# The last stage of a fused two-layer kernel: norms tile by tile, output stored from the normed rows, residual loads by tile, a wait of its own for the encoder's weights

### What does this kernel compute?

```python
x = x + _L1_xattn_ref(ctx_1024, ctx_1024, _layernorm(x), mask, ...)      # sampled attention; its Wo product is in the last stage
x = x + _L1_ffn_ref(_layernorm(x), ...)

def _L1_ffn_ref(inputs, W_enc, b_enc, W_s2c, b_s2c, Wr, br, W1, b1, W2, b2, W_c2s, b_c2s, W_dec, b_dec, ln_g, ln_b):
    enc = sigmoid(inputs @ W_enc + b_enc)                  # 512 -> 1024
    cont = enc @ W_s2c + b_s2c                             # 1024 -> 64
    gate = top-2 of softmax(cont @ Wr + br), normalised    # 8 experts
    h = relu(cont @ W1[e] + b1[e]);  y = h @ W2[e] + b2[e]   # 64 -> 512 -> 64, every expert
    dec = sigmoid(sum_e gate[e] * y[e] @ W_c2s + b_c2s) @ W_dec + b_dec   # 64 -> 1024 -> 512
    return layernorm(dec) * ln_g + ln_b
```

### What was edited?

Both norms are now interleaved by tile: a tile's statistics follow the addition of the tile behind it. Each tile gets its own signal after the norm, and TensorE turns tile by tile. The output is written to `ln` instead of `acc` and stored by tile, so that the residual of the next group is loaded into `acc` tile by tile, behind each store's issue. The one later input that comes from memory (group 2) goes to `he`, once the experts of the group before have read it. Among the weights the encoder's come before W1 and are waited for alone; the split of W1 moves behind the first norm on VectorE and into the encoder on ScalarE.

```diff
     def load_ca(g):
-        sp.dma_start(ln[:, 0:TILES[g], :], cs[:, tiles(g), :]).then_inc(ca_in, 16)
+        sp.dma_start((he if g else ln)[:, 0:TILES[g], :], cs[:, tiles(g), :]).then_inc(ca_in, 16)
-    def load_acc(g):
-        sp.dma_start(acc[:, 0:TILES[g], :], xs[:, tiles(g), :]).then_inc(acc_in, 16)
+    def load_acc(g, n):
+        sp.dma_start(acc[:, n, :], xs[:, FIRST[g] + n, :]).then_inc(acc_in[n], 16)
...
-        sp.dma_start(dst, src, ...).then_inc(wo_in if i < 2 else w_in, 16)
+        sp.dma_start(dst, src, ...).then_inc(wo_in if i < 2 else we_in if i < 4 else w_in, 16)
         if i == 1:
-            load_acc(0)
+            for n in range(TILES[0]):
+                load_acc(0, n)
+        if i == 3:
             for r in (0, MM):
                 ...                                      # loads of W1 into he
     for g in range(NG):
-        sp.wait_ge(out_done, g + 1)
-        sp.dma_start(od[:, tiles(g), :], acc[:, 0:TILES[g], :]).then_inc(stored, 16)
         if g + 1 < NG and FIRST[g + 1] < OLD:
+            sp.wait_ge(he_used, (g + 1) * STEPS)
             load_ca(g + 1)
-        sp.wait_ge(stored, 16 * (g + 1))
-        if g + 1 < NG:
-            load_acc(g + 1)
+        for n in range(TILES[g]):
+            sp.wait_ge(out_done, DONE[g] + n + 1)
+            sp.dma_start(od[:, FIRST[g] + n, :], ln[:, n, :]).then_inc(stored, 16)
+            if g + 1 < NG and n < TILES[g + 1]:
+                load_acc(g + 1, n)
 # TensorE
-    pe.wait_ge(ln_done, g + 1)
-    turn(g, ln, 1)
+    turn_normed(g)                                       # waits ln_done by tile, turns tile by tile
     if g == 0:
-        pe.wait_ge(w_lo, len(parts))
-        pe.wait_ge(w_in, 16 * (NW - 2))
+        pe.wait_ge(we_in, 32)
     ...                                                  # encoder
+    if g == 0:
+        pe.wait_ge(w_in, 16 * (NW - 4))
 # ScalarE, encoder of group 0
+    if g == 0 and k == 5:
+        act.wait_ge(both_in, 16 * 2 * len(parts))
+        for src, dst in zip(staged, parts):
+            act.copy(dst, src).then_inc(w_hi, 1)
 # VectorE, first norm (the second one likewise, from m and rows into ln)
-    for n in range(nt):
-        dve.wait_ge(m_full[n], used(g, n, OUTP) + 1)
-        dve.tensor_tensor(acc[:, n, :], m[n][:, :], acc[:, n, :], ALU.add).then_inc(m_free[n], 1)
-    for n in range(nt):
-        dve.wait_ge(m_free[n], used(g, n, OUTP) + 2)
-    layer_norm(steps, dve, None, acc, ln, stats, mv, rstd, nt)
-    dve.sem_inc(ln_done, 1)
+    for n in range(nt + 1):
+        if n < nt:
+            dve.wait_ge(m_full[n], used(g, n, OUTP) + 1)
+            dve.tensor_tensor(acc[:, n, :], m[n][:, :], acc[:, n, :], ALU.add).then_inc(m_free[n], 1)
+        if n > 0:
+            dve.wait_ge(m_free[n - 1], used(g, n - 1, OUTP) + 2)
+            steps.did(dve.bn_stats(stats[:, n - 1, :], acc[:, n - 1, :]))
+    steps.settle()
+    deviations(steps, dve, stats, mv, rstd, nt)
+    if g > 0:
+        dve.wait_ge(stored, 16 * DONE[g])
+    for n in range(nt):
+        dve.tensor_scalar(ln[:, n, :], acc[:, n, :], mv[:, n, 0:1], rstd[:, 2, n:n + 1], ALU.subtract, ALU.mult).then_inc(ln_done, 1)
     sample(PAUSES[g][0])
+    if g == 0:
+        ...                                              # W1 low parts, which stood ahead of the groups
```

More of the change, by code:

```diff
@@ L94, in layer_norm @@
 def layer_norm(steps, eng, passed, x, out, stats, mv, rstd, TT=TT):
-    var, half, y, sq = (rstd[:, i, 0:TT] for i in range(4))
     for t in range(TT):
@@ L103, in layer_norm, with deviations @@
         eng.sem_inc(passed, 1)
+    deviations(steps, eng, stats, mv, rstd, TT)
+    if out is not None:
+        y = rstd[:, 2, 0:TT]
+        for t in range(TT):
+            steps.did(eng.tensor_scalar(out[:, t, :], x[:, t, :], mv[:, t, 0:1], y[:, t:t + 1],
+                                        ALU.subtract, ALU.mult))
+        steps.settle()
+def deviations(steps, eng, stats, mv, rstd, TT):
+    var, half, y, sq = (rstd[:, i, 0:TT] for i in range(4))
     for t in range(TT):
@@ L119, in layer_norm @@
         steps.did(eng.scalar_tensor_tensor(out=y, in0=sq, scalar=1.5, in1=y, op0=ALU.add, op1=ALU.mult))
[L120 to L124, removed]
         steps.settle()
@@ L1816, in ffn_last @@
     NG = len(TILES)
+    DONE = [sum(TILES[:g]) for g in range(NG + 1)]
     OLD = (B - 1) * S // P
@@ L1856, in ffn_last @@
         m = [t.ps(f"m{i}", [P, G]) for i in range(4)]
-        wo_in, w_in, both_in, w_hi, w_lo, ca_in, acc_in, cb_used = (t.sem(n) for n in ("wo_in", "w_in", "both_in", "w_hi", "w_lo", "ca_in", "acc_in", "cb_used"))
+        wo_in, we_in, w_in, both_in, w_hi, w_lo, ca_in, cb_used = (
+            t.sem(n) for n in ("wo_in", "we_in", "w_in", "both_in", "w_hi", "w_lo", "ca_in", "cb_used"))
+        acc_in = t.sems("acc_in", 4)
         t_full, t_out = t.sems("t_full", 4), t.sems("t_out", 4)
@@ L1896, in _ @@
             loads = [(wo_s[:, :, :], woT.rearrange("(c p) n -> p c n", p=P)), (rows[:, 0, :], row_of(bo, D)),
-                     (we_s[:, :, :], w_enc.rearrange("(c p) n -> p c n", p=P)),
+                     (we_s[:, :, :], w_enc.rearrange("(c p) n -> p c n", p=P)), (be_c[:, :], b_enc.rearrange("(c p) -> p c", p=P)),
                      (ws_s[:, :, :], w_s2c.rearrange("(c p) n -> p c n", p=P)), (wr_s[:, :], wr),
@@ L1901, in _ @@
                      (wd_s[:, :, :], w_dec.rearrange("(c p) n -> p c n", p=P)),
-                     (be_c[:, :], b_enc.rearrange("(c p) -> p c", p=P)), *((bs_c[r:r + MM, :], b_s2c.rearrange("(m a) -> m a", a=1)) for r in (0, MM)),
+                     *((bs_c[r:r + MM, :], b_s2c.rearrange("(m a) -> m a", a=1)) for r in (0, MM)),
                      (b1_c[:, :, :], b1.rearrange("e (k p) -> p e k", p=P)), (bc_c[:, :], b_c2s.rearrange("(c p) -> p c", p=P)),
@@ L1908, in _ @@
             for i, (dst, src) in enumerate(loads):
-                sp.dma_start(dst, src, allow_slow_non_contiguous=True).then_inc(wo_in if i < 2 else w_in, 16)
+                sp.dma_start(dst, src, allow_slow_non_contiguous=True).then_inc(wo_in if i < 2 else we_in if i < 4 else w_in, 16)
                 if i == 1:
-                    load_acc(0)
+                    for n in range(TILES[0]):
+                        load_acc(0, n)
+                if i == 3:
                     for r in (0, MM):
@@ L1916, in _ @@
             for g in range(NG):
-                sp.wait_ge(out_done, g + 1)
-                sp.dma_start(od[:, tiles(g), :], acc[:, 0:TILES[g], :]).then_inc(stored, 16)
                 if g + 1 < NG and FIRST[g + 1] < OLD:
+                    sp.wait_ge(he_used, (g + 1) * STEPS)
                     load_ca(g + 1)
-                sp.wait_ge(stored, 16 * (g + 1))
-                if g + 1 < NG:
-                    load_acc(g + 1)
+                for n in range(TILES[g]):
[3 more added lines that the diff above has]
+                        load_acc(g + 1, n)
+            sp.wait_ge(stored, 16 * DONE[NG])
         @block.tensor
@@ L1937, in turn, with turn_normed, tile @@
                     mm.then_inc(t_full[c], 1)
+            def turn_normed(g):
                 for c in range(C):
-                    pe.wait_ge(t_out[c], g * TU[c] + (use + 2))
-            def tile(g, row, o, n, N, left, right):
+                    pe.wait_ge(t_out[c], g * TU[c] + 2)
+                for n in range(TILES[g]):
+                    pe.wait_ge(ln_done, DONE[g] + n + 1)
+                    for c in range(C):
+                        mm = pe.transpose(tb[c][:, n * P:(n + 1) * P], ln[:, n, c * P:(c + 1) * P], ident[:, :])
+                        if n == TILES[g] - 1:
+                            mm.then_inc(t_full[c], 1)
+            def tile(g, row, o, n, N, left, right, turned=None):
                 pe.wait_ge(m_free[o], used(g, o, row) + 1)
                 for c in range(n):
+                    if turned is not None:
+                        pe.wait_ge(t_out[c], g * TU[c] + (turned + 2))
                     mm = pe.matmul(m[o][:, 0:N], left(c), right(c), start=(c == 0), stop=(c == n - 1))
@@ L1985, in _ @@
                     pe.wait_ge(ca_in, 16 * sum(f < OLD for f in FIRST[:g + 1]))
-                    turn(g, ln, 0)
+                    turn(g, he if g else ln, 0)
                 else:
@@ L1993, in _ @@
                 for o in range(nt):
-                    tile(g, OUTP, o, C, D, lambda c: xT[:, c, o * P:(o + 1) * P], lambda c: wo_s[:, c, :])
-                pe.wait_ge(ln_done, g + 1)
-                turn(g, ln, 1)
+                    tile(g, OUTP, o, C, D, lambda c: xT[:, c, o * P:(o + 1) * P], lambda c: wo_s[:, c, :],
+                         turned=None if o else 0)
+                turn_normed(g)
                 if g == 0:
-                    pe.wait_ge(w_lo, len(parts))
-                    pe.wait_ge(w_in, 16 * (NW - 2))
+                    pe.wait_ge(we_in, 32)
                 for k in range(HC):
```

(58 more changed lines are left out.)

### What does the profiler show before the change?

One profiled execution on the slowest core, in us unless ns is written; L12 is line 12 of the kernel. 1 busy time (PEld: TensorE's weight loads), 2 busy tenths in 40 slices (PEclk: granted clock), 3 DMA queues, 4 the chain that ended last, 5 costly groups with the idle time before them and its releaser, 6 DMA issues. The chain is left out here.

```text
span 3860.0 us, 40022 instructions
## 1 busy us (share of the span) xinstructions
PE 3349.2 (87%) x13568; PEld 1893.5 (49%) x13568; DVE 2294.8 (59%) x3962; ACT 1313.7 (34%) x1694; POOL 1369.7 (35%) x1381
## 2 busy tenths in 40 slices
PE   8999699999799899869999969989859638796876
PEld 6777444444578644334444447863323213343344
DVE  4342466666443466568889846657858744554552
ACT  2111055555420055405555532004415303141332
POOL 1111100000000000035777724764354777776740
PEclk9999799999899899969999989999979868898986
DMA  6444612221331322053444235334244363212210
GB/s 205 143 158 138 137 34 50 49 49 20 104 135 44 112 56 52 28 128 74 105 105 104 71 113 179 97 100 128 67 137 100 86 166 81 74 56 81 64 38 14
DMA packets 337825, 355.10 MB, mean 92 GB/s; under 512 B 207904, under 2 KB 215008, under 8 KB 337264
## 3 DMA queue, kind: packets, MB, share of 16 engines
q1 hardware_dynamic: 269232, 210.17, 20.5%
q0 software_dynamic: 55168, 136.70, 12.5%
q10 hardware_dynamic: 13248, 5.95, 0.6%
HBM read 255.91 MB, written 96.76 MB: 91 GB/s over the span
## 5 line engine op out<-in xcount | busy, mean ns | idle before, releaser
L518 POOL DMA_INDIRECT smp_rows<-table,smp_idx x1280 | 1288.9, 1007 | 1069.1 <-issue 434.8
L1289 DVE TENSOR_REDUCE cross_mx<-cross_ps_a 128x1 f32<-128x512 f32 x846 | 552.1, 686 | 229.5 <-PE cross_ps_a L1129 208.7
L1254 ACT ACTIVATE cross_p<-cross_ps_b 128x1024 f32<-128x1024 f32 x512 | 496.5, 1021 | 386.8 <-PE cross_ps_b L1152 379.2
L1141 PE MATMUL cross_ps_o<-cross_p,cross_v 128*33 128x512 f32 x2048 | 490.2, 600 | 0.0
L1129 PE MATMUL cross_ps_a<-cross_kst,cross_qst 96*128 96x512 f32 x846 | 344.9, 468 | 62.5 <-DVE cross_oT L1346 51.7
L743 POOL IOTA self_pos_i<- 128x640 int32 x1 | 1.6, 1620 | 885.6 <-POOLq L86 885.6
L1129 PEld LDWEIGHTS cross_ps_a<-cross_kst,cross_qst 96*128 96x128 f32 x846 | 148.7, 198 | 301.7 <-issue 148.3
L1152 PE MATMUL cross_ps_b<-cross_qst,cross_kst 97*128 97x512 f32 x1024 | 286.4, 402 | 0.7 <-ACT cross_p L1254 0.3
L1141 PEld LDWEIGHTS cross_ps_o<-cross_p,cross_v 128*33 128x33 f32 x2048 | 98.0, 110 | 251.1 <-issue 244.0
L1152 PEld LDWEIGHTS cross_ps_b<-cross_qst,cross_kst 97*128 97x128 f32 x1024 | 191.5, 191 | 54.8 <-issue 12.1
L1289 DVE TENSOR_REDUCE self_mx<-self_ps_a 128x1 f32<-128x512 f32 x227 | 147.6, 686 | 83.1 <-PE self_ps_a L1129 76.6
(11 more groups left out here) (471 smaller groups left out, 5887.8 us busy)
## 6 DMA issues: line engine op xcount, KB each, us to landing
smp_rows<-table,smp_idx POOLq DMA_INDIRECT x1280
table<-proj_kv POOLq DMA_DIRECT2D x32, 512.0 KB, 8.8
cross_kst<-k_hi SPq DMA_DIRECT2D x64, 256.0 KB, 5.4
moe_raw<-in_L_ffn_W_experts SPq DMA_DIRECT2D x16, 1024.0 KB, 5.3
v<-proj_vo POOLq DMA_DIRECT2D x8, 1056.0 KB, 5.8
cross_v<-v SPq DMA_DIRECT2D x32, 264.0 KB, 6.8
proj_x<-in_ctxT SPq DMA_DIRECT2D x8, 1024.0 KB
k_hi<-proj_kh POOLq DMA_DIRECT2D x8, 1024.0 KB, 4.8
```

The costliest lines, as they stand in the source:

```text
L518: pool.indirect_dma_start(self.rows[u][:, s, :], None, table, bass.IndirectOffsetOnAxis(self.idx[u][:, s:s + 1], 0)).then_inc(self.gathere ...
L1141: mm = pe.matmul(ps_o[u % 2][64 * i:64 * i + V1, :], v[u][:, s if KT == 1 else 2 * s + i, :], p[s % PR][:, i * HALF:(i + 1) * HALF], start ...
L1254: act.activation(p[s % PR][:, :], ps_b[s % 2][:, :], ACT.Exp, scale=SCALE).then_inc(exp_done[s % 2], 1)
L1289: dve.tensor_reduce(mx[:, a, i:i + 1], ps_a[i][:, :], X, ALU.max).then_inc(a_free[i], 1)
```

### How fast was the old version?

| | before |
|---|---|
| time, median of 3 runs (lowest to highest) | 3874.55 us (3874.27 to 3877.42) |
| profiled execution: its own time, span | 3861.83 us, 3860.0 us |
| granted TensorE clock, mean over the span | 0.918 |
| busy share of the span: PE, DVE, ACT, POOL | 87%, 59%, 34%, 35% |
| stretch 3322 to 3361 us, between groups 0 and 1: PE busy, granted clock | 19.5 of 39 us, 0.78 |
| stretch 3480 to 3532 us, between groups 1 and 2: PE busy, granted clock | 21.6 of 52 us, 0.70 |
| stretch 3532 to 3650 us, inside group 2: PE busy, granted clock | 109.3 of 118 us, 0.97 |

### Did it help?

The kernel now needs 1.2% less time.

The changed kernel takes 3827.29 us, median of 4 runs (3822.23 to 3830.17), beside 3874.41 us for the kernel before, now 4 runs. The ratio is 0.9879, 95% interval 0.9862 to 0.9896. The profiled execution took 3828.48 us over a span of 3826.7 us; the profiled execution of the kernel before took 3861.83 us.

The account below looks back on a forecast made before the run. The prediction took the pace of GpSimd's gathers to bound the last stage, leaving 33.5 + 5.5 = 39 us of some 66 us unhindered gain. It forecast 3835.5 us, between 3828 and 3846.

Parts of the forecast that it names:

- The unhindered gain of 66 us: Last stage, unhindered by gathers: about 20 us at the start, 10, 22, 9 and 5 between groups, some 66 in all.
- The gathers as a second pace: GpSimd's gathers in the last stage keep 52.8 us a half, so everything up to half 31 gains at most 36 us.
- The last boundary: Between groups 3 and 4, behind the gathers: adds its 5 us, entered in the sum as 5.5 us.
- The fear that smaller transfers and denser VectorE work would slow the gathers: Each gather a seventh slower, about 60 us over eight halves behind 23, time near 3893 us; slower got chance 0.02.
- the last subtraction: Whole kernel: the summed gain of 39 us taken off the earlier kernel's median of 3874.55 us, giving 3835.5 us.
- The sum of 39 us: Last stage's total gain: 33.5 us up to half 31 plus 5.5 us at the boundary behind the gathers.

### Why the mechanism of the prediction held and its time did not

**The main cause of the outcome.** The change takes about 68 us out of the last stage's chain of norm, store, load and norm, and the pace of GpSimd's gathers takes some 21 to 32 us of that back: they fetch, beside the main work, the rows of the half tiles 21 to 31 of the sampled attention, VectorE works three half tiles off in each of the first three groups, and the third of them (23, 26, 29) stands ahead of its decoder work. With half of each gather left out, the changed kernel ran at 3794.51 us and the kernel before, cut in the same way, at 3863.03 us: 68.5 us apart. With all gathers the two are 40.8 us apart (3865.66 and 3824.91 us in one session) or 47.1 us (3874.41 and 3827.29 us in another); in the session of the halved kernels the changed kernel with its encoder held back, which elsewhere cost 1.0 us, was 36.6 us ahead (3864.89 and 3828.31 us). GpSimd's pace of about 53 us a half tile did not move, and the waits of VectorE for gathered rows grew from 12.2 to 132.3 us. How the 68 us divide among the single cuts (tile-wise norms, early input, tile-wise residuals) was not run.

**The unhindered gain of 66 us** was right in sum: 68.5 us as just said. It had been put together from 20 us at the start and 10, 22, 9 and 5 us at the four boundaries between groups. Counted to VectorE's first decoder tile of each group, the traces of the two halved kernels give 23.3, 5.9, 20.5, 9.0 and 9.3 us, and 3.6 us of the last are a shorter last group (50.9 instead of 54.5 us). The total is as close as it is partly because these misses cancel.

**The gathers as a second pace** were right, and in their sizes. The prediction took 52.8 us a half tile from the trace of before, found that one fetch had stood 10.0 us for a buffer, and put half 29 at 464 us and half 31 at 569 us behind the first gather of the stage. They came at 463.4 and 571.4 us in the first profile of the changed kernel and at 464.6 and 571.7 us in the second. The start of half 31 came forward by 34.1 and 33.8 us, and 33.5 us had been forecast. That an earlier first encoder is lost in this pace was shown directly: with the encoder held back by some 24.6 us the kernel took 3825.93 us beside 3824.91 us.

**The last boundary**, behind the gathers, was put at 5.5 us. From the start of half 31 to the end it gained 113.8 - 108.1 = 5.7 us in the second profile and 113.8 - 104.7 = 9.1 us in the first. The 3.4 us between these lie in the last group, where TensorE's granted clock differed from one profile of the changed kernel to the other (last section), so they are no steady part of the gain. Both profiles of the kernel before, with all and with half the gathers, have the long last group (54.5 us); whether the change makes the short one likelier is open.

**The fear that smaller transfers and denser VectorE work would slow the gathers** did not come true: three halves took 158.9 and 157.7 us after, 158.4 us before. The residual loads, now 256 KB each, held VectorE up for 17.5 us in all instead of 37.4 us.

**The step that failed** is the last subtraction. The sum of 39 us, which the second profile's stage met with 39.5 us, was taken off the median of 3874.55 us, with a range of 7.5 us below and 10.5 us above. The rows came from an execution of 3861.83 us, 12.7 us under that median, so the base itself was uncertain by more than the range allowed. The kernel before ran at 3864.89 us (13 runs) and 3865.66 us (7 runs) in the later sessions; the changed kernel moved less, from 3827.29 to 3824.91 us. Taken off these later medians, the same 39 us give 3826 and 3827 us, 1 to 2 us from the changed kernel's 3824.91 us. The first session's difference of 47.1 us, with an interval of 40.3 to 53.5 us from the ratio's 0.9896 and 0.9862, is thus 8 us above the forecast, and the time of 3827.29 us lies 0.7 us under its lower end of 3828 us. A miss by so little, beside runs of one kernel from 3822.23 to 3830.17 us, could as well have been a hit. The first profile of the changed kernel accounts for 43.2 us in the stage (719.3 to 676.1 us), the 3.4 us of the last group among them. Nothing measured says why the kernel before was slow in the first session. The code ahead of the last stage is the same in both kernels, and eight single profiles enter that stage anywhere between 3140.7 and 3150.6 us, with and without the change. A spread of that size would be enough, but no run ties it to a session, so the cause of the high first base stays open.

### What carries over to other kernels?

When one engine's steady side job (here gathers on GpSimd, 53 us for each half tile) feeds places inside the main work, note its arrival times from the trace before adding up waits: here a gain ahead of a late arrival was taken up by the wait for it, and only what lay behind the last arrival, or what let the side job itself start sooner, counted in full. Halving the side job in both versions of the kernel shows in two runs how much of a gain it withholds. And where the profiled execution and the median of three timed runs differ by 12.7 us, a range of 7.5 us below and 10.5 us above median minus gain is too narrow, however well the gain is known.

### What did the runs show of the hardware that was not expected?

The same instructions of the last group took 50.8 us in one profile of the changed kernel and 54.5 us in another. The difference goes with TensorE's granted clock. Three stretches of that group (encoder to the first expert products, experts and the product ahead of the decoder, decoder) in the first profile:

```profile
3766.90:3781.60 14.70, 13.26 (x120) 12.45 (x120) 0.85 (x4) 7.10 (x18) 0.00 (x0) 0.92 0.01 1
3781.60:3810.40 28.80, 25.84 (x130) 19.77 (x129) 5.06 (x21) 15.53 (x43) 0.00 (x0) 0.53 0.00 1
3810.40:3817.50 7.10, 7.06 (x16) 2.89 (x16) 0.00 (x1) 0.00 (x0) 0.00 (x0) 1.00 0.00 0
```

and in the second:

```profile
3764.90:3780.40 15.50, 14.05 (x116) 13.41 (x114) 0.84 (x4) 6.74 (x19) 0.00 (x0) 0.83 0.00 1
3780.40:3810.30 29.90, 27.48 (x136) 20.93 (x133) 5.06 (x21) 16.30 (x43) 0.00 (x0) 0.50 0.00 1
3810.30:3819.40 9.10, 9.06 (x16) 3.73 (x16) 0.00 (x0) 0.00 (x0) 0.00 (x0) 0.78 0.00 0
```

The 16 decoder multiplications took 7.1 us at a granted clock of 1.00 and 9.1 us at 0.78. Through the experts, with TensorE about 90% busy on short multiplications, the clock was granted at 0.50 to 0.53, the lower of its two levels (1.2 and 2.4 GHz) nearly throughout. The Trainium skill, page "TensorE: Matmul & The Clock Gate", section "Part 1: The HAM clock gate", says that the gate's window runs freely and does not start with the kernel, so that the same kernel meets the change of clock at another point from run to run; the two profiles of one kernel agree with that. No run here separates it from other reasons.

GpSimd is the engine that a gather occupies: its 428 gathers of the stage took 437.4 us of it, 1.02 us each (437.5 us in the kernel before), and VectorE started half 29 1.6 us behind the end of the last of its 40 gathers (3612.37 to 3614.01 us). The Trainium skill, page "DMA: Bandwidth & Descriptors", section "SWDGE vs HWDGE vs iDMA", says that for a DMA issued from GpSimd a program on GpSimd computes the descriptors; the busy time agrees. It would also explain why the pace stayed at 53 us a half tile while everything around it moved, but no run separates GpSimd's own time in a gather from the transfer's.
